# Key-value prefix states of the linear attention: six products a batch replaced by three and running sums on VectorE

## The chip, the core and the metric

The kernel runs on one core of one Trainium2 chip. The metric is the time of one execution on the device, in microseconds; the median of three runs before the change is 250.63 us (250.4 to 252.49). Engines are called TensorE (PE in the profile, its weight loads PEld), VectorE (DVE), ScalarE (ACT), GpSimd (POOL) and SyncE (SP, which here issues DMAs).

## The reference

Four batches of 512 tokens with 128 features pass a transformer block: layer norm, a sliding-window attention and a linear attention side by side, a mixing projection, a residual, an MLP, and a linear layer with fake fp8 quantisation. What matters here is the linear attention. It has 16 heads of 8 features and goes through each batch in four chunks of 128 tokens:

```python
def step(carry, inp):
    S, z = carry
    qi, ki, vi = inp
    A = jnp.einsum('bhce,bhde->bhcd', qi, ki) * tril
    num = jnp.einsum('bhce,bhef->bhcf', qi, S) + jnp.einsum('bhcd,bhdf->bhcf', A, vi)
    den = jnp.einsum('bhce,bhe->bhc', qi, z) + A.sum(-1)
    o = num / (den[..., None] + 1e-06)
    S = S + jnp.einsum('bhce,bhcf->bhef', ki, vi)
    z = z + ki.sum(2)
    return ((S, z), o)
```

The state (S, z) that chunk n uses is the sum of the key-value products of the chunks before it. Chunk 0 needs none; chunks 1, 2 and 3 need the sums over one, two and three chunks.

## The kernel before

Each engine runs a program written out by hand; the engines meet at semaphores only. The work is laid out in steps `s`, from -7 to 57. A batch has 14 window tiles (`NT`), and step `s` handles the exponential of tile `s`, the row maxima of tile `s + 7` (`LEAD`) and the product with the values of tile `s - 2` (`LAG`). Linear tiles, and the preparation of the next batch, are put into fixed steps by the tables `LIN_AT` and `PREP`. Batch 0 is prepared ahead of step 0, where VectorE works through the row maxima of seven tiles before the first exponential tile.

The loop on TensorE, in a step: score tile for the exponential (`exp_scores`, L452), score tile for the maxima (`max_scores`, L434), product with the values (`window_out`, L492, and `lin_out`, L507), linear score tile (`lin_scores`, L471), then preparation (among it `key_values`, L391), the state product (`state_out`, L519) and the turns (L528, L535). The score tiles share two PSUM buffers, `sc0` and `sc1`, taken in turn: a new one waits for whoever reads the tile two before it. The maxima's tile is read by VectorE (`top`, L1477), the exponential's by ScalarE (L1113), the linear one by ScalarE (L1120). GpSimd masks what ScalarE wrote (L965 and L967 for window tiles, L973 for linear ones). The products with keys, turns and projections go through two other PSUM buffers, `misc0` and `misc1`, again in turn.

The key-value states of a batch are computed once, in `key_values` (step -3 for batch 0, step 11 of the batch before for the others). The keys of a chunk are the weights, the values and a column of ones the moving operand, 16 x 9 = 144 columns. The three prefix sums are three regions of one PSUM buffer, each accumulated there: chunk 0 goes to regions 0, 1 and 2, chunk 1 to regions 1 and 2, chunk 2 to region 2. A product mixes all heads, so `states` on VectorE (L1436), one step later, multiplies each region by `own`, which is 1 where row and column belong to the same head, and writes `state` in SBUF. In step 12 VectorE's order is: `states`, the maxima of the tile (`top`), the split of finished maxima (L1490, L1491), and the normalisation of a finished block comes ahead of the maxima of the next tile (L1498, L1501). `state` is read by `state_out` from the second window tile of a block on, several steps later.

`step(ins)` on VectorE makes the instruction raise a semaphore and VectorE wait for it before the next one.

Of the kernel before, what the change touches and what calls it, by code (L numbers as in the profile page):

```python
# [7 lines left out]
E = 8  # L8
C = 128
# [20 lines left out]
ALU = mybir.AluOpType  # L30
# [11 lines left out]
def attention_block_kernel(nc, x, g1, b1, Wqkv_a, bqkv_a, Wp_a, bp_a, Wqkv_s, bqkv_s, Wo_s, bo_s,  # L42
                           Wo, bo, gm, bm, W1, b1m, W2, b2m, ffn_w, ffn_b, out):
    B, L, D = x.shape
    N = L // C
# [43 lines left out]
    with ExitStack() as ctx:  # L89
        def sb(name, shape, dt=F32):  # L90
            return ctx.enter_context(nc.sbuf_tensor(name, shape, dt))
# [59 lines left out]
        k_nat = sb("k_nat", [P, L])  # L151
        v = [sb(f"v{k}", [P, N, 2, VLEN]) for k in range(2)]
        state = [sb(f"state{k}", [P, N - 1, H, VP]) for k in range(2)]
# [121 lines left out]
        def misc_of(use):  # L275
            return misc[misc_no[use] % 2]
# [7 lines left out]
        def wait_misc_full(eng, use):  # L284
            eng.wait_ge(misc_full, misc_no[use] + 1)
# [4 lines left out]
        def misc_free(use):  # L290
            return misc_drained[misc_no[use] % 2]
# [7 lines left out]
        def wait_misc_drained(eng, use):  # L299
            eng.wait_ge(misc_free(use), misc_no[use] // 2 + 1)  # L300
# [21 lines left out]
        def _(pe):  # L322
            def open_misc(use):
                u = misc_no[use] = len(misc_no)
                if u >= 2:
                    pe.wait_ge(misc_drained[u % 2], u // 2)
                return misc[u % 2]
# [54 lines left out]
            def key_values(b):  # L382
                wait_misc_drained(pe, ("kT", b))
                wait_misc_drained(pe, ("v0", b))
                wait_misc_drained(pe, ("v1", b))
                m = open_misc(("kv", b))
                w = H * (E + 1)
                for c in range(N - 1):
                    vals = v[b % 2][:, c, 1, VP:VP + H * VS].rearrange("p (h f) -> p h f", f=VS)[:, :, 0:E + 1]
                    for r in range(c, N - 1):  # L390
                        ins = nc.tensor.matmul(m[:, r * w:(r + 1) * w], k_nat[:, c * C:(c + 1) * C], vals,  # L391
                                               start=(c == 0 and r == 0), stop=(c == r), skip_group_check=True)
                ins.then_inc(misc_full, 1)

            def prepare(b, s):
                if s == PREP["xT"]:
                    turn_tokens(b)
                for i in (KA, QA, KS, QS):
                    if s == PREP[i]:
                        project(b, i)  # L400
                for k in range(2):
                    if s == PREP[f"v{k}"]:
                        values(b, k)
                if s == PREP["kT"]:
                    turn_keys(b)
                if s == PREP["kv"]:
                    key_values(b)
# [282 lines left out]
            m = open_misc(("xT", 0))  # L690
            for n in range(N):
                pe.wait_ge(xh_chunk, n + 1)
                ins = nc.tensor.transpose(m[:, n * C:(n + 1) * C], x1_all[:, 0, n, :], ident[:, :])
# [16 lines left out]
            for s in range(-LEAD, END + 1):  # L710
# [23 lines left out]
                if s == KV_AT:  # L734
                    key_values(0)
# [595 lines left out]
        def _(dve):  # L1331
            steps = [0]

            def step(ins):
                steps[0] += 1
                ins.then_inc(dve_step, 1)
                dve.wait_ge(dve_step, steps[0])
# [93 lines left out]
            def states(b):  # L1431
                use = ("kv", b)
                wait_misc_full(dve, use)
                w = H * (E + 1)
                for r in range(N - 1):
                    ins = nc.vector.tensor_tensor(state[b % 2][:, r, :, 0:E + 1],  # L1436
                                                  misc_of(use)[:, r * w:(r + 1) * w].rearrange("p (h f) -> p h f", h=H),
                                                  own[:, :, :], ALU.mult)
                ins.then_inc(misc_free(use), 1)

            def prepare(b, s):
                for i in (QS, KS):
                    if s == PREP[i] + 1:
                        elu_begin(b, i)
                    if s == PREP[i] + 3 and i == QS:
                        elu_end(b, i)
                if s == PREP["v0"] + 1:
                    values(b, 0)
                if s == PREP["kv"] + 1:
                    states(b)  # L1450
# [166 lines left out]
            for s in range(-LEAD, END + 1):  # L1617
# [10 lines left out]
                if s == KV_AT + 1:  # L1628
                    dve.wait_ge(own_ready, 2 * G)
                    states(0)  # L1630
# [103 lines left out]
```

## Time and profile before

| | |
|---|---|
| median of three runs | 250.63 us (250.4, 250.63, 252.49) |
| the profiled execution | 251.74 us |
| its span on the core | 250.0 us |
| mean granted TensorE clock | 0.986 of full |
| TensorE, VectorE, ScalarE, GpSimd busy | 87%, 75%, 70%, 62% |

The span is the time from the first to the last instruction in the trace; the execution's own time is 1.74 us longer. Times in rows of the trace are counted from the start of the span. The busy share of TensorE includes the overlap of pipelined matmuls, so it is not a measure of how full it is. A float32 matmul stands in the trace as two weight loads and two matmuls.

### The profile page before, as it was taken

How to read it: one execution, taken by the hardware profiler on the slowest of the kernel's cores; microseconds unless marked ns; L12 is line 12 of the kernel's file. 1: busy time of each engine (PE TensorE's matmuls, PEld its weight loads, DVE VectorE, ACT ScalarE, POOL GpSimd, SP SyncE). 2: the span in 40 equal slices, each digit the busy share in tenths (PEclk: the TensorE clock that was granted, in tenths of full speed). 3: DMA queues.
4: the chain of work that ended last, by engine and by line, in shares of the span. 5: the costliest groups of instructions: out<-in, count | busy, mean ns of one | idle time of the engine just before them, and what ended most of it. 6: DMA issues, size and time to landing. Idle time of an engine off the chain costs nothing. (4 is left out here: it accounts for less than half of the span.)

```text
span 250.0 us, 8422 instructions
## 1 busy us (share of the span) xinstructions
PE 218.6 (87%) x3237; PEld 149.6 (60%) x3241; DVE 187.1 (75%) x832; ACT 173.8 (70%) x301; POOL 155.0 (62%) x203
## 2 busy tenths in 40 slices
PE   4997866698979997998998889979889998999994
PEld 4854433365656754755675557657657765589764
DVE  6867998466986749599665677987776999989433
ACT  4379183878889788777587776777776899744630
POOL 8132601696889959737977775599867697021054
PEclk9999799999999999999799999999999999999999
DMA  5727471444055106202510350054000050001012
GB/s 148 199 64 205 108 204 40 117 115 125 2 159 150 41 16 183 75 4 62 151 49 16 96 142 25 4 132 129 5 4 5 4 173 3 1 0 45 0 43 86
DMA packets 26274, 19.56 MB, mean 78 GB/s; under 512 B 4469, under 2 KB 26106, under 8 KB 26234
## 3 DMA queue, kind: packets, MB, share of 16 engines
q1 hardware_dynamic: 24786, 18.88, 27.6%
q8 instruction: 26, 0.43, 0.7%
q10 hardware_dynamic: 1448, 0.14, 0.5%
q14 instruction: 14, 0.11, 0.2%
HBM read 3.42 MB, written 1.05 MB: 18 GB/s over the span
## 5 line engine op out<-in xcount | busy, mean ns | idle before, releaser
L1477 DVE CUSTOM_DVE_ANT_0 masked_s<-sc,mask_band 128x192 bf16<-128x192 f32 x192 | 56.9, 352 | 13.1 <-PE sc L434 12.8
L1113 ACT ACTIVATE pe_ring<-sc 128x1024 f32<-128x1024 f32 x56 | 57.5, 1027 | 10.0 <-PE sc L452 9.6
L965 POOL TENSOR_SCALAR_AFFINE_SELECT pe_ring<-pe_ring 128x512 f32<-128x512 f32 x48 | 30.6, 637 | 23.8 <-ACT pe_ring L1113 23.7
L1120 ACT ACTIVATE pl_ring<-sc 128x1024 f32<-128x1024 f32 x32 | 32.8, 1025 | 14.1 <-PE sc L471 14.1
L973 POOL TENSOR_SCALAR_AFFINE_SELECT pl_ring<-pl_ring 128x1024 f32<-128x1024 f32 x32 | 35.0, 1093 | 9.4 <-ACT pl_ring L1120 9.3
L492 PE MATMUL acc<-pe_ring,v 128*32 128x128 f32 x896 | 36.5, 281 | 0.0
L967 POOL TENSOR_SCALAR_AFFINE_SELECT pe_ring<-pe_ring 128x512 f32<-128x512 f32 x48 | 33.2, 693 | 0.0
L452 PE MATMUL sc<-stack 64*128 64x128 bf16 x448 | 22.3, 219 | 4.2 <-DVE maxc L1477 4.1
L492 PEld LDWEIGHTS acc<-pe_ring,v 128*32 128x32 f32 x896 | 21.3, 110 | 7.4 <-issue 0.9
L452 PEld LDWEIGHTS sc<-stack 64*128 64x128 bf16 x448 | 12.8, 94 | 18.4 <-issue 17.8
L434 PE MATMUL sc<-stack 64*64 64x192 bf16 x384 | 17.4, 257 | 5.2 <-DVE maxc L1477 4.0
L1477 DVE DVE_READ_ACCUMULATOR2_ANT maxc<- 128x1 f32 x256 | 21.2, 83 | 0.0
L507 PE MATMUL acc<-pl_ring,v 128*32 128x128 f32 x512 | 20.3, 277 | 0.0
L943 POOL TENSOR_TENSOR parts<-rest,parts 128x512 bf16<-128x512 f32 x16 | 18.6, 1164 | 1.3
L471 PE MATMUL sc<-stack 64*128 64x128 bf16 x256 | 12.7, 219 | 6.2 <-ACT pe_ring L1113 5.9
L365 PE MATMUL misc<-xT,w_cols 128*128 128x512 f32 x32 | 16.9, 620 | 0.8 <-ACT stack L1048 0.8
L941 POOL CAST parts<-rest 128x512 bf16<-128x512 f32 x16 | 10.2, 636 | 11.8 <-DVE rest L1385 9.1
L630 PE MATMUL sc<-stack,w 128*128 128x512 f32 x32 | 15.3, 604 | 0.7 <-ACT stack L1231 0.7
L471 PEld LDWEIGHTS sc<-stack 64*128 64x128 bf16 x256 | 7.2, 94 | 14.5 <-ACT pe_ring L1113 11.7
L507 PEld LDWEIGHTS acc<-pl_ring,v 128*32 128x32 f32 x512 | 15.0, 112 | 0.1
L434 PEld LDWEIGHTS sc<-stack 64*64 64x64 bf16 x384 | 7.0, 105 | 12.6 <-DVE maxc L1477 6.5
L1477 DVE CUSTOM_DVE_ANT_0 masked_s<-sc,mask_win 128x128 bf16<-128x128 f32 x64 | 14.1, 285 | 0.0
(199 smaller groups left out, 462.6 us busy)
## 6 DMA issues: line engine op xcount, KB each, us to landing
stack<-parts SPq DMA_DIRECT2D x96, 128.0 KB, 2.5
stack<-zeros SPq DMA_DIRECT2D x11, 128.0 KB, 2.9
rest<-L_attn_x SPq DMA_DIRECT2D x4, 256.0 KB, 3.9
xn_all<-L_attn_x SPq DMA_DIRECT2D x3, 256.0 KB, 4.3
out<-phi_q SPq DMA_DIRECT2D x3, 256.0 KB, 2.3
w<-L_attn_W SPq DMA_DIRECT2D x2, 256.0 KB, 3.7
xn_all<-L_attn_x SPq DMA_DIRECT2D x4, 64.0 KB, 1.9
stack<-c_cols SPq DMA_DIRECT2D x16, 16.0 KB
```

What stands on the lines that cost most here:

```text
L434: ins = nc.tensor.matmul(dst[64 * z:64 * z + 64, o:o + BAND], q[s * ROWS:(s + 1) * ROWS, h, t:t + 64], k[s * ROWS:(s + 1) * ROWS, h, t - C ...
L452: ins = nc.tensor.matmul(dst[:, s * 512 + o:s * 512 + o + C], k[s * ROWS:(s + 1) * ROWS, h, key * C:(key + 1) * C], q[s * ROWS:(s + 1) * R ...
L471: ins = nc.tensor.matmul(dst[:, o:o + C], k[s * ROWS:(s + 1) * ROWS, 4 * tau + j, n * C:(n + 1) * C], q[s * ROWS:(s + 1) * ROWS, 4 * tau + ...
L492: ins = nc.tensor.matmul(a[32 * ct:32 * ct + 32, u * C:(u + 1) * C], v[b % 2][:, key, 0, o:o + 32], p[:, src:src + C], start=first_in(U, c ...
L507: ins = nc.tensor.matmul(a[32 * j:32 * j + 32, 256 + u * C:256 + (u + 1) * C], v[b % 2][:, n, 1, o:o + 32], p[:, u * 512 + j * C:u * 512 + ...
L943: pool.tensor_tensor(parts[i][:, 2, :], rest[i][:, :], parts[i][:, 1, :], ALU.subtract)\
L965: pool.affine_select(out=prev, in_=prev, pattern=[[0, 4], [-1, C]], compare_op=ALU.is_gt, fill=0.0, base=0, channel_multiplier=1)
L967: pool.affine_select(out=cur, in_=cur, pattern=[[0, 4], [1, C]], compare_op=ALU.is_ge, fill=0.0, base=0, channel_multiplier=-1).then_inc(e ...
L973: pool.affine_select(out=p, in_=p, pattern=[[0, 8], [1, C]], compare_op=ALU.is_ge, fill=0.0, base=0, channel_multiplier=-1).then_inc(lin_m ...
L1113: nc.scalar.activation(dst, src, ACT.Exp).then_inc(sc_free(use), 1)
L1120: nc.scalar.activation(pl_ring[:, lt % RL, :], sc_of(use)[:, :], ACT.Copy).then_inc(sc_free(use), 1)
L1477: ins = nc.vector.tensor_tensor_reduce(out=masked_s[:, g % 2, o:o + w], in0=sc_of(use)[:, o:o + w], in1=mask, scale=1.0, scalar=2 * NEG, o ...
```

## The change

TensorE now computes each chunk's product once, into its own region: three products a batch, each a group by itself. VectorE masks the three regions as before, then adds region 0 to region 1 and region 1 to region 2, in `state` in SBUF. As each addition reads what the instruction before it wrote, VectorE waits for itself ahead of each. The release of the PSUM buffer moves from the last multiplication to the last addition. Nothing else moves; the order of all other instructions is as it was.

```diff
@@ key_values (TensorE)
                 for c in range(N - 1):
                     vals = v[b % 2][:, c, 1, VP:VP + H * VS].rearrange("p (h f) -> p h f", f=VS)[:, :, 0:E + 1]
-                    for r in range(c, N - 1):
-                        ins = nc.tensor.matmul(m[:, r * w:(r + 1) * w], k_nat[:, c * C:(c + 1) * C], vals,
-                                               start=(c == 0 and r == 0), stop=(c == r), skip_group_check=True)
+                    ins = nc.tensor.matmul(m[:, c * w:(c + 1) * w], k_nat[:, c * C:(c + 1) * C], vals,
+                                           start=True, stop=True)
                 ins.then_inc(misc_full, 1)
@@ states (VectorE)
                     ins = nc.vector.tensor_tensor(state[b % 2][:, r, :, 0:E + 1],
                                                   misc_of(use)[:, r * w:(r + 1) * w].rearrange("p (h f) -> p h f", h=H),
                                                   own[:, :, :], ALU.mult)
+                step(ins)
+
+                for r in range(1, N - 1):
+                    ins = nc.vector.tensor_tensor(state[b % 2][:, r, :, 0:E + 1], state[b % 2][:, r, :, 0:E + 1],
+                                                  state[b % 2][:, r - 1, :, 0:E + 1], ALU.add)
+                    if r < N - 2:
+                        step(ins)
                 ins.then_inc(misc_free(use), 1)
```

## Rows read from the trace of the kernel before

**Rows 1.** Timeline, batch 0: start, length (us), engine, line, tiles [idle before <- releaser].

```profile
38.07 0.73 DVE L1436 TENSOR_TENSOR state<-misc,own 128x144 f32<-128x144 f32 x3
...
39.94 0.17 DVE L1490 TENSOR_SCALAR c_parts<-maxc 128x16 bf16<-128x16 f32 x1
...
40.05 0.40 PE L452 MATMUL sc<-stack 64*128 64x128 bf16 x8 [0.72 <-DVE maxc L1477]
40.15 0.18 DVE L1491 SCALAR_TENSOR_TENSOR c_parts<-maxc,c_parts 128x16 bf16<-128x16 f32 x1
```

**Rows 2.** Timeline, around the products and states of batch 1.

```profile
77.98 1.79 PE L391 MATMUL misc<-v,k_nat 128*128 128x144 f32 x12
...
79.66 0.47 ACT L1129 ACTIVATE acc_s<-acc,eps_col 128x256 f32<-128x256 f32 x1
...
79.80 0.74 DVE L1436 TENSOR_TENSOR state<-misc,own 128x144 f32<-128x144 f32 x3 [2.17 <-PE misc L391]
79.87 1.09 POOL L973 TENSOR_SCALAR_AFFINE_SELECT pl_ring<-pl_ring 128x1024 f32<-128x1024 f32 x1
...
80.14 1.03 ACT L1113 ACTIVATE pe_ring<-sc 128x1024 f32<-128x1024 f32 x1
...
80.45 0.35 DVE L1477 CUSTOM_DVE_ANT_0 masked_s<-sc,mask_band 128x192 bf16<-128x192 f32 x1
...
82.73 0.36 DVE L1498 RECIPROCAL rden<-misc 128x32 f32<-128x32 f32 x1 [0.25 <-PE misc L528]
...
84.57 0.08 DVE L1477 DVE_READ_ACCUMULATOR2_ANT maxc<- 128x1 f32 x1
...
84.95 0.36 PE L434 MATMUL sc<-stack 64*64 64x192 bf16 x8
```

**Rows 3.** View of line L391: durations in ns min/median/max, first and last start.

```profile
L391 PE MATMUL misc<-v,k_nat x48: 287/288/395, 35.5 to 171.3; 128*128 128x144 f32 x48
```

**Rows 4.** View of one line, for three VectorE lines: ns min/median/max.

```profile
L1520 DVE TENSOR_TENSOR wq<-k_nat,xT x1: 294/294/294, 212.0 to 212.0; 128x128 bf16<-128x128 f32 x1
...
L1491 DVE SCALAR_TENSOR_TENSOR c_parts<-maxc,c_parts x16: 174/538/553, 33.2 to 195.9; 128x16 bf16<-128x16 f32 x16
...
L1415 DVE TENSOR_TENSOR rest<-phi_k,parts x4: 687/941/978, 25.8 to 167.4; 128x512 f32<-128x512 f32 x4
```

**Rows 5.** Timeline, VectorE and GpSimd at 69 us.

```profile
69.08 1.09 POOL L973 TENSOR_SCALAR_AFFINE_SELECT pl_ring<-pl_ring 128x1024 f32<-128x1024 f32 x1 [0.60 <-ACT pl_ring L1120]
...
69.56 1.15 DVE L1415 TENSOR_TENSOR rest<-phi_q,parts 128x512 f32<-128x512 f32 x1 [0.44 <-ACT parts L1074]
```

**Rows 6.** Busy GpSimd in a stretch: length, busy (instructions), clock, DMA share, GB/s.

```profile
35.90:41.50 5.60, 0.07 (x1) 1.00 0.33 95
```

**Rows 7.** Timeline, around the states of batches 2 and 3.

```profile
126.07 1.09 POOL L973 TENSOR_SCALAR_AFFINE_SELECT pl_ring<-pl_ring 128x1024 f32<-128x1024 f32 x1 [0.29 <-ACT pl_ring L1120]
...
126.69 0.74 DVE L1436 TENSOR_TENSOR state<-misc,own 128x144 f32<-128x144 f32 x3 [1.95 <-PE misc L391]
...
171.61 0.74 DVE L1436 TENSOR_TENSOR state<-misc,own 128x144 f32<-128x144 f32 x3 [0.94 <-PE misc L391]
171.78 1.09 POOL L973 TENSOR_SCALAR_AFFINE_SELECT pl_ring<-pl_ring 128x1024 f32<-128x1024 f32 x1
...
171.94 1.02 ACT L1113 ACTIVATE pe_ring<-sc 128x1024 f32<-128x1024 f32 x1 [0.39 <-PE sc L452]
```

**Rows 8.** Busy TensorE in a stretch, columns as in rows 6.

```profile
120.00:121.00 1.00, 1.00 (x21) 0.50 0.59 176
```

**Rows 9.** Timeline, TensorE: the same program steps in batches 1 and 2.

```profile
118.96 0.47 PE L452 MATMUL sc<-stack 64*128 64x128 bf16 x8 [0.76 <-DVE maxc L1477]
...
122.81 0.40 PE L452 MATMUL sc<-stack 64*128 64x128 bf16 x8
...
165.21 0.40 PE L452 MATMUL sc<-stack 64*128 64x128 bf16 x8 [0.76 <-DVE maxc L1477]
...
167.82 0.40 PE L452 MATMUL sc<-stack 64*128 64x128 bf16 x8
```

## The prediction

> **What bounds the kernel now.** I read the page's busy shares first: none of the four engines reaches 90% of the span, so the end is set by a chain that passes from one to another. The chain of waits reaches back only over the last few us, where the change has nothing; so I went to the timeline around each of the four places where the key-value products run, and asked what waits there. The reader is to see two situations. In batch 0, before the first exponential tile, TensorE waits for VectorE: the first score tile of the exponential pass starts at 40.05 after 0.72 us of waiting for the row-maximum pass (L1477) to give its PSUM buffer back, and VectorE, whose busy time is nearly gapless there, is what it waits for [rows 1]. In batches 1 to 3 the chain goes ScalarE (exponential tile) to TensorE and back, and VectorE has slack: it sits idle 2.17 us in front of the state multiplication, waiting for the very products that the change shortens [rows 2].
>
> **What is removed.** The line of the products has 48 matmul records, 12 a batch, two for each of six float32 products [rows 3]. Twelve take 1.79 us [rows 2], the last one alone about 0.288 [rows 3], so one record adds (1.79 - 0.288) / 11 = 0.137 us. Three products fewer are six records: 0.82 us of TensorE per batch, 3.3 us in all. That is the most that the removal can give.
>
> **What is added.** Per batch two VectorE additions of 128x144 float32, both inputs in SBUF, and two more waits of VectorE for itself. The nearest addition-like row with both inputs in SBUF is 128x128 at 294 ns [rows 4]; the 16 further columns, at the rate found below for batch 1 (512 columns in 0.54 us), add 0.02: 0.31 us. Its bounds are 0.17 us (16 columns wide, L1491 [rows 4]) and 0.69 us (the 512-wide L1415 at its shortest [rows 4]). The gap that a self-wait leaves is 0.03 us (L1490 starts at 39.94 and lasts 0.17, L1491 starts at 40.15 [rows 1]). Today the three multiplications occupy 0.65 us before the next instruction starts, though the last ends at 0.74 (79.80 and 80.45 [rows 2]), since an unwaited successor starts early. With the waits it is 0.74 + 0.03 + 0.31 + 0.03 + 0.23 (the second addition up to where its successor may start) = 1.34 us, against 0.65: **0.69 us more of VectorE per batch**, 0.4 to 1.3 by the bounds, when nobody disturbs the additions. The Trainium skill (VectorE: DVE Perf Modes, section The DRAIN you can't avoid) says that a VectorE instruction starts only when the pipe is empty, so that a semaphore in between costs nothing. By that rule the batch would cost 2 x 0.31 = 0.62 us; the rows of this case, with a successor 0.09 us early, decide for 0.69.
>
> **Batch 0.** GpSimd does nothing from 35.9 to 41.5 (0.07 us busy) [rows 6], so the additions are undisturbed. VectorE's chain runs from the multiplications (38.07) through two row-maximum passes to the buffer TensorE waits for. Products that end 0.82 us earlier help nobody: TensorE then waits longer for the same VectorE, and the multiplications started without waiting. All later work hangs on that first exponential tile. Cost: +0.69 us, fully on the path.
>
> **Batch 1.** TensorE reaches the next score tile 0.82 us sooner, but ScalarE, which must take it, is busy with copies: L1129 starts at 79.66 and its successor may start about 0.37 later (0.47 long, less 0.1, the overlap of VectorE's unwaited instructions, taken for ScalarE too), at 80.03, where the exponential now starts at 80.14 [rows 2]. So only 0.1 us of the 0.82 arrives; the rest becomes TensorE idle time. VectorE's multiplications now start at 79.80 - 0.82 = 78.98 and end at 79.72; the additions follow. Undisturbed, the next maximum pass would start at 78.98 + 1.34 = 80.32, still earlier than today's 80.45.
>
> But they are disturbed. VectorE's instruction with two SBUF inputs that meets a running GpSimd instruction ends only behind it: L1415 (512 wide) started at 69.56 while GpSimd ran from 69.08 to 70.17, and ended at 70.71, 0.54 us after it [rows 5], where 0.69 us is its shortest whole length [rows 4]. L1491 is 174 ns alone, 538 ns in the median [rows 4]. So I take: held until GpSimd's instruction ends, then 0.54 x 144 / 512 = 0.15 us for 144 columns. A second consequence: a GpSimd instruction already queued goes between the two additions. The Trainium skill (SBUF — State Buffer, section Who interferes with whom) states this as an exclusive lock: a VectorE instruction with two SBUF inputs contends with a GpSimd instruction that reads SBUF, and the later one fully blocks. By that rule, the trace agrees; without the lock the time would be that of the first rival below.
>
> In batch 1 GpSimd is in one L967 that ends about 79.92, with L973 right behind it, at 79.87 to 80.96 [rows 2]. Addition one is ready at 79.75, is held to 79.92, ends at 80.07; L973 slides by 0.15 to 81.11; addition two is held behind it and ends about 81.27, and the next maximum pass starts at 81.20, **0.75 us later than today**. The slack behind it: VectorE idles 0.25 us before L1498 (82.73), and its next maximum pass ends at 84.65 where TensorE needs the buffer at 84.95 [rows 2]: 0.55 us. So 0.75 - 0.55 = +0.2 us, and the 0.1 gained on ScalarE is lost with it.
>
> **Batch 2.** GpSimd runs one L973 from 126.07 to 127.16 [rows 7], then has nothing. Addition one waits for its end, 127.31; addition two is free; the maximum pass starts about 127.57, 0.22 later than today's 127.34 (0.65 behind 126.69 [rows 7]), inside the slack. ScalarE's arrangement is that of batch 1: -0.1 us.
>
> **Batch 3.** ScalarE idled 0.39 us before its exponential at 171.94 [rows 7], so up to 0.49 us could be gained. But L973 runs at 171.78 to 172.87, between the additions [rows 7]: the second one ends at about 173.17 and the pass starts at 173.10 where it started 0.65 after 171.61, at 172.26: 0.84 later. Minus the slack 0.55: +0.3 us, and no gain.
>
> **Sum**, against the profiled execution: +0.69 + 0.2 - 0.1 + 0.3 = +1.1 us. That execution took 251.74 us, of which 250.0 are span; after: 252.8 and 251.1. The median of the three runs is 250.63, 1.1 below the profiled one; I put the same difference on it: **251.7 us**.
>
> **The rivals.**
> *Additions not held, or their lateness absorbed.* If GpSimd does not hold a strided 144-column addition, or VectorE wins the turns, batches 1 to 3 give back 0.1 + 0.1 + 0.49 and batch 0 costs 0.69: 0.0, so 250.6 us. For: 2.17 us of idle time before the multiplications [rows 2]. Against: of the 16 L1491 at least half are held, as the median of 538 ns says [rows 4]. Chance 0.18.
>
> *TensorE's time counts.* TensorE is the busiest engine; if its 0.82 us were on the path in batches 1 to 3 and only batch 0 paid, the sum is 0.69 - 2.46 = -1.8: 248.8 us; without batch 0's cost, 247.3. Against: ScalarE has no idle time before 80.14. Chance 0.04.
>
> *The slower side: the lateness is passed on.* One mechanism, at L1490/L1491 behind the late maximum pass: L1491 reads two SBUF inputs, and with the pass 0.75 us late they meet the next L973 (1.09 us) instead of a gap. It decides once the pass is about 0.85 us late: at the 0.75 us of batch 1 the split is issued just ahead of GpSimd's next linear mask. Then L1498, the token turn and the next pass are all a further 0.6 to 0.9 late, beyond any slack. Three batches at 0.8 plus 0.69: +3.1, 253.7 us. Chance 0.08.
>
> *TensorE's clock.* The granted clock is 0.50 of full (1.2 instead of 2.4 GHz) in 120 to 121 us [rows 8]; before it TensorE had waited 0.76 us for VectorE [rows 9]. The same piece of program takes 122.81 - 118.96 = 3.85 us there and 167.82 - 165.21 = 2.61 us in the next batch at the full level [rows 9]: 1.2 us for one fall. The change makes idle time on TensorE and shifts phases, so it can add a fall (batch 0 has most idle time): 1.1 + 1.2, 252.9 us, chance 0.11; or remove one: 250.5 us, chance 0.09. The Trainium skill (TensorE: Matmul & The Clock Gate, section What's actually happening) says that the throttled level is the default and activity releases it. By that rule idle time added is a risk; here the trace agrees in that the half level stands behind a wait, though the same wait 46 us later (165.21) has no fall behind it.
>
> **Numbers.** Forecast 0.50. The range 250.1 to 253.3 covers it with its bounds (0.4 to 1.3 for batch 0, 0 to 0.5 for each of the others), the first rival and both clock cases; outside stay the TensorE case (0.04), most of the slower one (0.07) and some spread of a run (the three runs shown lie 2.1 us apart). One per cent is 2.5 us, about what a measurement of this kernel can tell: faster by more, below 248.1, 0.03; slower by more, above 253.1, 0.12 (0.07 from the passed-on case, 0.05 from an added clock fall); within, 0.85.
>
> **What would show it.** Right: 24 matmul records on the products' line, 0.97 us a batch; eight additions, two of about 0.31 us in batch 0, and at least three of the other six at 0.4 us or more, ending just behind a GpSimd instruction; the first exponential score tile about 0.7 us later than 40.05; TensorE's idle time up by about as much as its busy time fell. Wrong: additions at 0.31 us beside running GpSimd instructions (first rival); exponential tiles in batches 1 to 3 that come 0.8 us closer to the products (second); L1490 or L1491 of batch 1 or 3 near 1 us (third); a further stretch at 0.50 (fourth).

## The result and the profile after

The median of seven runs of the changed kernel is 253.85 us (251.94 to 256.95). The kernel before, run beside it, came to 251.65 us (seven runs, 249.5 to 252.49), so its own median stood 1.0 us above the 250.63 us that the forecast started from. The ratio is 1.0107, 95% interval [1.0067, 1.0147]: 2.7 us slower, where +1.1 us and 251.7 us were forecast. A second measurement of twelve runs gave 1.0098 [1.0053, 1.0143]. The comparison leaves out runs that are over 1.5% above the fastest of their kernel, seven of the change's nineteen, so the ratio is smaller than the mean difference of all runs in the last table.

The profiled execution took 256.95 us, of which 254.3 are span. The page's first line, and the views of the lines that the change touches (duration in ns min/median/max, first and last start):

```profile
span 254.3 us, 8382 instructions
```

```profile
L390 PE MATMUL misc<-v,k_nat x24: 287/290/608, 36.9 to 173.2; 128*128 128x144 f32 x24
```

```profile
L1441 DVE TENSOR_TENSOR state<-state x8: 309/340/1077, 40.2 to 174.7; 128x144 f32<-128x144 f32 x8
```

The edit does what it says: 24 matmul records where 48 stood [rows 3], and eight additions, the shortest at 309 ns.

To see where the time went I cut the span at instructions that both kernels have: the row-maximum pass of the fourth score tile (M3) and the exponential tiles on ScalarE, numbered from E0. The table is worked out from the starts of these instructions in the two traces.

| stretch (us) | before | after | difference |
|---|---|---|---|
| start to M3 (nothing of the change in it) | 35.85 | 37.26 | +1.41 |
| M3 to E0 (batch 0's states) | 4.64 | 5.33 | **+0.69** |
| E0 to E1 | 4.23 | 5.11 | +0.88 |
| E1 to E11 | 31.86 | 31.85 | -0.01 |
| E11 to E17 (batch 1's states) | 18.51 | 18.38 | -0.13 |
| E17 to E25 | 28.38 | 28.39 | +0.01 |
| E25 to E31 (batch 2's states) | 18.10 | 17.98 | -0.12 |
| E31 to E39 | 26.70 | 26.67 | -0.03 |
| E39 to E43 (batch 3's states) | 11.33 | 12.95 | **+1.62** |
| E43 to the end | 70.43 | 70.36 | -0.07 |

The start belongs to no variant: M3 stood anywhere from 33.5 to 37.3 us in the fourteen profiles of this study. E0 to E1 is the clock (below). What is left, 0.69 - 0.13 - 0.12 + 1.62 and -0.1 of small change, is **+2.0 us that the change brings by its timing alone, in this profile**. A second profile of the same kernel (experiment 8) gives +2.9: there batch 2 costs 0.69 us as well.

**Batch 0.** Timeline of VectorE and TensorE (start, length, engine, line, tiles, idle before and its releaser):

```profile
39.48 0.73 DVE L1435 TENSOR_TENSOR state<-misc,own 128x144 f32<-128x144 f32 x3
40.25 0.66 DVE L1441 TENSOR_TENSOR state<-state 128x144 f32<-128x144 f32 x2
40.82 0.35 DVE L1483 CUSTOM_DVE_ANT_0 masked_s<-sc,mask_band 128x192 bf16<-128x192 f32 x1
```

```profile
42.16 0.40 PE L451 MATMUL sc<-stack 64*128 64x128 bf16 x8 [0.66 <-DVE maxc L1483]
```

From the multiplications to the next pass it is 40.82 - 39.48 = 1.34 us, as worked out, and TensorE waits for the same pass as before [rows 1].

**Batch 1.** The additions and what comes behind them, VectorE and GpSimd:

```profile
82.79 1.42 DVE L1441 TENSOR_TENSOR state<-state 128x144 f32<-128x144 f32 x2
82.83 1.21 POOL L972 TENSOR_SCALAR_AFFINE_SELECT pl_ring<-pl_ring 128x1024 f32<-128x1024 f32 x1
82.98 1.03 ACT L1112 ACTIVATE pe_ring<-sc 128x1024 f32<-128x1024 f32 x1
...
84.13 0.35 DVE L1483 CUSTOM_DVE_ANT_0 masked_s<-sc,mask_band 128x192 bf16<-128x192 f32 x1
...
84.67 0.63 POOL L966 TENSOR_SCALAR_AFFINE_SELECT pe_ring<-pe_ring 128x512 f32<-128x512 f32 x1
...
85.35 0.17 DVE L1496 TENSOR_SCALAR c_parts<-maxc 128x16 bf16<-128x16 f32 x1
...
85.56 0.17 DVE L1497 SCALAR_TENSOR_TENSOR c_parts<-maxc,c_parts 128x16 bf16<-128x16 f32 x1
85.60 1.10 POOL L972 TENSOR_SCALAR_AFFINE_SELECT pl_ring<-pl_ring 128x1024 f32<-128x1024 f32 x1 [0.30 <-ACT pl_ring L1119]
```

The second addition is held until GpSimd's L972 is over (82.83 + 1.21 = 84.04) and ends 0.17 us later, at 84.21. The pass starts 1.15 us behind the exponential of its step, where it was 0.31 (80.45 and 80.14, [rows 2]): 0.84 late. And then the lateness is paid back. The split (L1496, L1497) starts in the gap between GpSimd's L966, over at 85.30, and L972, at 85.60. It takes 0.17 and 0.17 us. Before the change the same two met a running L967:

```profile
81.68 0.22 DVE L1490 TENSOR_SCALAR c_parts<-maxc 128x16 bf16<-128x16 f32 x1
81.82 0.64 POOL L967 TENSOR_SCALAR_AFFINE_SELECT pe_ring<-pe_ring 128x512 f32<-128x512 f32 x1
81.93 0.55 DVE L1491 SCALAR_TENSOR_TENSOR c_parts<-maxc,c_parts 128x16 bf16<-128x16 f32 x1
```

**Batch 3.** The same piece of program, and what hangs on it:

```profile
174.15 1.04 ACT L1112 ACTIVATE pe_ring<-sc 128x1024 f32<-128x1024 f32 x1
174.33 1.48 DVE L1441 TENSOR_TENSOR state<-state 128x144 f32<-128x144 f32 x2
174.49 1.16 POOL L972 TENSOR_SCALAR_AFFINE_SELECT pl_ring<-pl_ring 128x1024 f32<-128x1024 f32 x1
...
175.73 0.34 DVE L1483 CUSTOM_DVE_ANT_0 masked_s<-sc,mask_band 128x192 bf16<-128x192 f32 x1
...
176.85 1.08 POOL L972 TENSOR_SCALAR_AFFINE_SELECT pl_ring<-pl_ring 128x1024 f32<-128x1024 f32 x1
176.96 1.01 DVE L1496 TENSOR_SCALAR c_parts<-maxc 128x16 bf16<-128x16 f32 x1
...
177.91 1.26 POOL L949 TENSOR_TENSOR x_all<-xn_all,b_mix 128x512 f32<-128x512 f32 x1
...
178.00 1.21 DVE L1497 SCALAR_TENSOR_TENSOR c_parts<-maxc,c_parts 128x16 bf16<-128x16 f32 x1
...
179.51 0.42 DVE L1507 TENSOR_TENSOR nat<-misc,rden 128x256 f32<-128x256 f32 x1
...
179.99 0.44 PE L534 MATMUL misc<-ident,nat 128*128 128x128 f32 x2 [1.31 <-DVE nat L1507]
```

Counted from E39, the exponential of this step (E40) comes 0.51 us earlier than before (3.17 against 3.68), since ScalarE had been waiting for TensorE there [rows 7]; the pass comes 0.75 later (4.75 against 4.00). So the pass stands 1.58 us behind the exponential where it was 0.32 (172.26 and 171.94), 1.26 late, and GpSimd's masks go with ScalarE. The split misses the gap: L972 starts at 176.85, the split's first half at 176.96, and it is held for 1.01 us. GpSimd's next instruction (L949, 1.26 us) goes in between and holds the second half for 1.21 us. That is 2.2 us for two instructions of 16 columns that take 0.34 us alone, and TensorE waits 1.31 us for the normalisation behind them. 0.51 us are gained at E40 and 2.13 lost from there to E43: +1.62.

**Batch 2** has additions of 615 and 309 ns and no such meeting in this profile; its pass is 0.68 us behind the exponential. A fall of the clock at 122.1 us stands just ahead of it, and batch 2 looks different without it (experiment 8).

### The profile page after: what moved, and what is told of

It is laid out like the page before. It is cut to its first block and busy times, and to the rows that moved or that the text cites. A ratio compares the mean times of both kernels' runs of the same rounds, so it can differ in the third digit from the quotient of the medians.

```text
span 254.3 us, 8382 instructions
## 1 busy us (share of the span) xinstructions
PE 220.1 (87%) x3213; PEld 148.7 (58%) x3217; DVE 190.6 (75%) x840; ACT 173.3 (68%) x301; POOL 154.9 (61%) x203
## 5 line engine op out<-in xcount | busy, mean ns | idle before, releaser
L972 POOL TENSOR_SCALAR_AFFINE_SELECT pl_ring<-pl_ring 128x1024 f32<-128x1024 f32 x32 | 35.1, 1096 | 10.6 <-ACT pl_ring L1119 10.4
L966 POOL TENSOR_SCALAR_AFFINE_SELECT pe_ring<-pe_ring 128x512 f32<-128x512 f32 x48 | 33.1, 690 | 0.0
L365 PE MATMUL misc<-xT,w_cols 128*128 128x512 f32 x32 | 18.1, 661 | 0.8 <-ACT stack L1047 0.8
L958 POOL TENSOR_SCALAR_AFFINE_SELECT pe_ring<-pe_ring 128x1024 f32<-128x1024 f32 x8 | 8.7, 1090 | 10.2 <-ACT pe_ring L1112 10.2
```

Source lines behind the costliest of these rows:

```text
L966: pool.affine_select(out=cur, in_=cur, pattern=[[0, 4], [1, C]], compare_op=ALU.is_ge, fill=0.0, base=0, channel_multiplier=-1).then_inc(e ...
L972: pool.affine_select(out=p, in_=p, pattern=[[0, 8], [1, C]], compare_op=ALU.is_ge, fill=0.0, base=0, channel_multiplier=-1).then_inc(lin_m ...
```

## The experiments

Each kernel ran beside the kernel before, twelve times (2, 11 and 12 six times); the stretches are of its one profile. "The ramp" is the stretch M3 to E0.

**1. Three products, no additions** (the prefix sums are left out).

```diff
-                for r in range(1, N - 1):
-                    ins = nc.vector.tensor_tensor(... ALU.add)
```

> Three products, no additions: the sums of the chunks are left out, so the states are those of single chunks. Theory A (VectorE's additions cost: 0.69 us in front of the first exponential tile, and in batch 3 the additions and the split behind them held by GpSimd, 1.6 us): all of the loss is gone and TensorE's gain arrives as far as ScalarE lets it, 0.1 + 0.1 + 0.5 us; against before -0.3% (0.996 to 1.000). Theory B (TensorE's idle time lets its clock fall once more, about 1 us, whatever VectorE does): the three missing products leave the same idle time ahead of the first exponential tile, so a mean granted clock near 0.971 as in the changed kernel, and +0.1 to +0.4% against before.

Measured: 0.9999 [0.9962, 1.0036]. Ramp 4.64, as before; batch 3's stretch 10.83, 0.50 less than before, all of it at E40 (3.17 us behind E39, as in the change); the rest of the stretches within 0.15. So the gift of the three products is 0.5 us in batch 3 and 0.1 in batch 1; the mean clock is 0.981, as before. The change's loss needs the additions.

**2. Six products and the additions on top** (each state then holds more than its sum).

```diff
+                    for r in range(c, N - 1):   # as before
+                # and L1438 to L1444 of the change
```

> Six products as before and the additions on top (the states then hold too much of the early chunks). Theory A: batch 0 costs 0.69 us as in the change; in batches 1 to 3 the additions start 0.82 us later than in the change, so the next row maxima are at least 0.7 us late each and up to 1.7 where GpSimd holds an addition: +1.0 to +1.8% (2.5 to 4.5 us) against before. Theory B: TensorE is as busy ahead of the first exponential tile as before, so no added fall: a mean clock near 0.986 and only what VectorE adds, +0.3 to +0.5%.

Measured: 1.0123 [1.0079, 1.0166]. Ramp 5.33; E25 to E31 20.15 (+2.05), E39 to E43 13.38 (+2.05). Without the shorter products the split is caught in batch 2 too, for the same 2 us. With the shorter products batch 2 is clear in the change's first profile and loses 0.69 us in its second.

**3. The sums read from PSUM.** Regions 1 and 2 are masked in place in PSUM, and the additions have one input there and one in SBUF.

```diff
-                for r in range(N - 1):
-                    ins = nc.vector.tensor_tensor(state[..r..], misc[..r..], own, ALU.mult)
+                for r in reversed(range(N - 1)):
+                    dst = regions[r] if r else state[b % 2][:, r, :, 0:E + 1]
+                    ins = nc.vector.tensor_tensor(dst, regions[r], own[:, :, :], ALU.mult)
...
-                    ins = nc.vector.tensor_tensor(state[..r..], state[..r..],
+                    ins = nc.vector.tensor_tensor(state[..r..], regions[r],
                                                   state[..r - 1..], ALU.add)
```

> The change, with regions 1 and 2 masked in place in PSUM and the additions taking that input from PSUM: as many instructions and waits, but no VectorE addition with two SBUF inputs. Theory A: no addition is held (all about 0.31 us), batch 3's split is on time, only the 0.69 us of batch 0 less the 0.1 to 0.5 of each later batch is left: 0.998 to 1.003 against before, about 1.5 us faster than the change. If the loss is not GpSimd's hold but the additions' length, or the clock: as the change, 1.007 to 1.015.

Measured: 1.0014 [0.9981, 1.0047]. The view of the additions' line:

```profile
L1441 DVE TENSOR_TENSOR state<-misc,state x8: 308/309/310, 36.8 to 170.0; 128x144 f32<-128x144 f32 x8
```

and the timeline of batch 3:

```profile
169.69 0.65 DVE L1441 TENSOR_TENSOR state<-misc,state 128x144 f32<-128x144 f32 x2
169.85 1.09 POOL L972 TENSOR_SCALAR_AFFINE_SELECT pl_ring<-pl_ring 128x1024 f32<-128x1024 f32 x1
```

All eight additions take 308 to 310 ns, also beside a running GpSimd instruction, where those with both inputs in SBUF took up to 1077. Batch 3's stretch is 11.64 (+0.31) instead of 12.95. With the hold off the additions, 1.3 of batch 3's 1.62 us are gone. The split there still meets GpSimd, though the pass is only 0.75 us behind the exponential: its halves take 0.66 and 1.07 us, which costs 0.8 us after the 0.51 gained. The ramp stays at 5.33.

**4. The change, batch 0's states moved from step -2 to step 0.**

```diff
-                if s == KV_AT + 1:
+                if s == 0:
```

> The change, with batch 0's states (multiplications and additions) moved two steps later on VectorE, behind the row maxima of tile 6 and so behind what the first exponential tile waits for. Theory A: the 0.69 us of the additions and the 0.65 us of the multiplications leave the front of the first exponential tile: 1.3 us faster than the change, +0.5% against before; batches 1 to 3 as in the change. Theory B: the mean clock stays near 0.971 or rises, because TensorE waits 1.3 us less there; with one fall less it is a further 1 us faster, about level with before.

Measured: 1.0068 [1.0027, 1.011]. The ramp falls to 4.00, 1.33 less than in the change: the 1.34 us of multiplications and additions have left it. Batch 3 keeps its 12.94.

**5. The kernel before, its batch 0 states moved in the same way.**

> The kernel before, with batch 0's state multiplications moved two steps later on VectorE, behind what the first exponential tile waits for. If VectorE is on the path there: the first exponential tile 0.65 us earlier behind the row maxima of tile 3 (4.0 instead of 4.64 us), 0.08 given back on the next tile, so 0.997 to 0.998 against before. If another wait takes its place: 1.000.

Measured: **0.9934 [0.9901, 0.9966]**, 249.64 us: faster than both kernels. Ramp 4.00 (-0.64), and no stretch behind it moves by more than 0.2. That accounts for 0.64 us, as expected. The ratio gives 1.65: 0.4 fewer falls of the clock (table below) may be part of the rest, and no stretch behind M3 shows it. The experiment shows that the three multiplications already stood on the path ahead of the first exponential.

**6. Late states, sums from PSUM, batch 3 as before** (edits 3, 4 and 7 together).

> Three products with sums taken from PSUM in batches 0 to 2, batch 0's states two steps later, batch 3 as before. Terms from the other traces: -0.64 + 0.08 in front of the first tiles, -0.12 and -0.12 in batches 1 and 2, 0 in batch 3: -0.8 us, 0.995 to 0.998 against before. If the additions in batch 0 at their later place reach the projection behind the same PSUM buffer, up to 0.7 us of it is given back: 1.000.

Measured: 0.9985 [0.9949, 1.002]. Ramp 4.00, batch 3 at 11.33. Behind E43 it is 72.50 instead of 70.43: 1.2 us of that are at a fall of the clock at 178.6 us, and 0.9 stand behind the last VectorE instruction. The ratio is a little above what was expected, and does not beat experiment 5.

**7. The change in batches 0 to 2, batch 3 as before.**

```diff
+                    if b == B - 1:
+                        for r in range(c, N - 1):
+                            ins = nc.tensor.matmul(m[:, r * w:(r + 1) * w], ...)   # as before
+                        continue
...
+                if b == B - 1:
+                    ins.then_inc(misc_free(use), 1)
+                    return
```

> The change in batches 0 to 2; batch 3 with six products and no additions, as before. If the 1.62 us of batch 3 come from the additions there being held by GpSimd and the split behind them: this stretch (fourth tile of window step 39 to 43) back at 11.3 us, and 1.6 us faster than the change, 1.000 to 1.003 against before. If they come from an earlier phase shift of the whole program: as the change, 13 us in that stretch.

Measured: 1.0095 [1.0054, 1.0135]. Batch 3's stretch is back at 11.32, and still the ratio has hardly moved. This contradicts the table above as the whole cause: by it 0.44 us (0.69 - 0.25) of timing would be left, and 2.4 us were measured. Part of the answer is timing that the table does not have. E25 to E31 takes 18.78 here, where it was 18.10 before and 17.98 in the change's first profile, and no fall of the clock lies in it. Batch 2's additions take 467 and 1076 ns, the pass is 1.31 us behind the exponential, and the second half of the split is held for 999 ns. So 1.2 us of timing are left.

**8. The change once more**, beside 5, 6 and 7.

> The changed kernel itself, unaltered, beside the others on one chip. If the extra falls of TensorE's clock in its first runs (mean granted clock 0.971 in most, against 0.978 to 0.986 before) belong to the change: again near 0.971 and 1.010 or more. If they belong to how those runs happened to start: clocks of 0.978 to 0.986 as in the kernel before, and the deterministic terms alone, 0.69 - 0.13 - 0.12 + 1.62 = 2.1 us: 1.006 to 1.010.

Measured: 1.0098 [1.0053, 1.0143], mean granted clock of the twelve runs 0.969. Its profile (257.1 us of span) repeats the ramp of 5.33 and the meeting in batch 3, where the split's halves take 1.02 and 1.21 us, and it has experiment 7's meeting in batch 2 (E25 to E31 is 18.79):

```profile
127.11 1.60 DVE L1441 TENSOR_TENSOR state<-state 128x144 f32<-128x144 f32 x2
127.31 1.03 ACT L1112 ACTIVATE pe_ring<-sc 128x1024 f32<-128x1024 f32 x1
127.39 1.16 POOL L972 TENSOR_SCALAR_AFFINE_SELECT pl_ring<-pl_ring 128x1024 f32<-128x1024 f32 x1
...
129.85 0.17 DVE L1496 TENSOR_SCALAR c_parts<-maxc 128x16 bf16<-128x16 f32 x1
...
129.93 1.09 POOL L972 TENSOR_SCALAR_AFFINE_SELECT pl_ring<-pl_ring 128x1024 f32<-128x1024 f32 x1
130.06 0.98 DVE L1497 SCALAR_TENSOR_TENSOR c_parts<-maxc,c_parts 128x16 bf16<-128x16 f32 x1
```

What differs from the first profile ahead of this place is where the clock fell: at 75.4 us, just ahead of batch 1's states, and not at 122. The profiles with the change in batches 1 and 2 fall into two kinds by it. With a fall just ahead of batch 2 and none ahead of batch 1 (the change's first profile, experiments 4 and 10) the pass stands 1.14 or 1.15 us behind the exponential in batch 1 and 0.68 in batch 2, and both escape. With the fall just ahead of batch 1 and none ahead of batch 2 (the second profile, 7 and 11) it is 0.68 and then 1.31 or 1.32, and batch 2 is caught for 0.7 us. That the fall's place is the cause is inferred from these six profiles; no run moved the fall alone.

### The clock

What is left over in experiment 7 beyond these 1.2 us goes with the granted clock. Every trace has stretches in which TensorE runs at the lower of its two levels, 1.2 GHz instead of 2.4 (0.50 of full). Each lasts about 3.4 us: 8 us at 0.79 are 8 x 0.21 x 2 = 3.4. In a span of 250 us one lowers the mean clock by 3.4 / 2 / 250 = 0.0068, so each run's mean clock counts them, also in the runs without a trace. (It counts them behind the last product too, where they cost nothing: experiment 7's profile has its fourth at 250.7 us of 252.2.) Every profile has a first one at 24 to 28 us, ahead of M3. Windows of TensorE (length, busy and instructions, granted clock, DMA share, GB/s), experiment 7 first and then the change in batch 0 alone (experiment 9):

```profile
72.00:80.00 8.00, 7.81 (x147) 0.79 0.57 150
92.00:124.00 32.00, 28.49 (x512) 1.00 0.33 87
...
164.00:171.00 7.00, 6.65 (x115) 0.76 0.54 146
```

```profile
72.00:80.00 8.00, 6.67 (x120) 0.79 0.62 165
92.00:124.00 32.00, 28.53 (x493) 1.00 0.29 78
146.00:151.00 5.00, 4.49 (x73) 1.00 0.44 116
164.00:171.00 7.00, 5.89 (x124) 1.00 0.54 142
```

Experiment 7 has one more, at 165.4 us. E31 to E39, where it lies, takes 28.24 instead of 26.70: 1.5 us for that one. In the change's first profile one begins just ahead of the ramp and one behind it, at 43.6 us (windows of TensorE):

```profile
36.00:41.00 5.00, 4.25 (x34) 0.66 0.48 137
43.00:48.00 5.00, 4.25 (x40) 0.66 0.30 82
```

The second is the +0.88 of E0 to E1; the first shows no loss, as the ramp is 5.33 us with or without it. The change's second profile has two late ones, at 147.1 and 181.2 us, and pays 1.6 and 1.25 us there. So what a fall costs depends on its place. The last four kernels ask which part of the change brings further ones on.

**9. The change in batch 0 alone. 10. In batches 1 and 2 alone.** (As in 7, with `b > 0` and `b in (0, B - 1)` for `b == B - 1`.)

> The change in batch 0 alone; batches 1 to 3 keep six products and no additions. Timing theory (only the stretches count): the first exponential tile comes 5.33 us after the row maximum of the fourth score tile instead of 4.64, nothing else moves: +0.69 us, ratio 1.003. Clock theory R (the longer wait of TensorE in the ramp of batch 0 brings on further falls of its clock later in the kernel): the mean granted clock of the runs sinks from about 0.980 towards 0.972 and the ratio is 1.006 to 1.010. Clock theory S (the falls come from the later batches' fewer products): clock 0.980, ratio 1.003.

> The change in batches 1 and 2 alone; batches 0 and 3 as before. Timing theory: the ramp stands at 4.64 us and the tail batch at 11.33 us; batches 1 and 2 give 0.25 us back: ratio 0.999. Clock theory S (fewer products and held additions in the later batches bring on further falls): mean clock 0.972 or less, ratio 1.004 to 1.008. Clock theory R (it is the ramp): clock 0.980, ratio 0.999.

Measured: 1.004 [0.9997, 1.0082] and 0.9997 [0.9965, 1.0029]; mean clocks 0.978 and 0.983. Each stretch of 9 and 10 is as the timing theory has it (ramp 5.34 and 4.64). Neither half by itself brings the further falls, or the meeting in batch 2: 9 has no additions there, and in 10 the fall stays at 117.5 us.

**11 and 12. Experiment 7 with the products repeated** three, two and one times, which gives TensorE its six again, in batch 0 (11) or in batches 1 and 2 (12).

```diff
+                    for _ in range(N - 1 - c if b == 0 else 1):
                         ins = nc.tensor.matmul(m[:, c * w:(c + 1) * w], ..., start=True, stop=True)
```

> The change in batches 0 to 2, batch 3 as before (the variant that came to 1.0095 at a mean clock of 0.972), with batch 0's three products issued three, two and one times over, so that TensorE has six again there; the result is the same. Timing theory: 0.69 us late in the ramp, 0.25 us back in batches 1 and 2: ratio 1.002, whatever the fillers. If TensorE's idle time in batch 0's ramp is what brings on the further falls, the mean clock goes back to 0.980 and the ratio to 1.002; if not, clock 0.972 and 1.008 to 1.010 as without fillers.

> The change in batches 0 to 2, batch 3 as before, with the three products of batches 1 and 2 issued three, two and one times over; batch 0 with three products. If the idle time that the removed products leave in batches 1 and 2 brings on the further falls, the mean clock goes back to 0.980 and the ratio to about 1.004 (0.69 us in the ramp and, as TensorE's time comes back, up to 0.25 us more); if it is the ramp, clock 0.972 and 1.008 to 1.010.

Measured: 11 gives 1.0148 [1.0089, 1.0207] at a mean clock of 0.972; 12 gives 1.0117 [1.0061, 1.0173] at 0.981. Fillers in batch 0 move no stretch by more than 0.2 us against experiment 7, and leave the clock where it was. With fillers in batches 1 and 2 the mean clock is back, but they also bring experiment 2's meeting in batch 2: E25 to E31 is 20.15 (+2.05), which makes up its ratio (the expectation missed that).

All kernels in one table. "Timing" adds up what a kernel's profile shows at the places where it differs from the kernel before: the ramp (+0.69 or -0.64), batch 1 (-0.13 where the change is in it, since a fall in E1 to E17 hides it in most profiles), batch 2 and batch 3; the change has two profiles. "Span" is the difference of the mean span of all its runs to that of the kernel before beside it (us); "more falls" is the difference of the mean clocks over 0.0068. The nineteen runs of the change are taken together and compared with the 249.4 us and 0.980 of the kernel before in the later measurements.

| kernel | timing | span | mean clock | more falls |
|---|---|---|---|---|
| the change (19 runs) | +2.0, +2.9 | +3.4 | 0.970 | 1.5 |
| 7, batch 3 as before | +1.2 | +2.5 | 0.972 | 1.2 |
| 11, 7 with fillers in batch 0 | +1.2 | +2.7 | 0.972 | 1.2 |
| 12, 7 with fillers in 1 and 2 | +2.6 | +2.0 | 0.981 | -0.1 |
| 9, batch 0 alone | +0.7 | +0.9 | 0.978 | 0.3 |
| 10, batches 1 and 2 alone | -0.2 | -0.8 | 0.983 | -0.4 |
| 2, six products and additions | +4.7 | +3.5 | 0.985 | -0.7 |
| 3, sums from PSUM | +0.8 | +0.6 | 0.982 | -0.1 |
| 4, states 0 late | +0.9 | +1.3 | 0.982 | -0.2 |
| 6, late, PSUM, batch 3 as before | -0.9 | +0.2 | 0.980 | 0.0 |
| 1, no additions | -0.6 | -0.4 | 0.981 | -0.1 |
| 5, before, states 0 late | -0.6 | -1.5 | 0.983 | -0.4 |

The nine kernels whose clock is about that of before come out within 1.2 us of their timing, in the mean 0.2 below it. 7 and 11, with 1.2 further falls each, lie 1.3 and 1.5 us above theirs, about what one fall costs in the traces. The change lies 1.4 us above the timing of its first profile and 0.5 above that of its second. So its 3.4 us are 2.0 to 2.9 us of timing and 0.5 to 1.4 that go with 1.5 further falls; two profiles cannot divide them more closely. Nor is all of the rest shown to be the clock: in three of the fourteen profiles (the change's second, 7 and 6) the stretch from the last VectorE instruction to the end takes 4.0, 4.0 and 3.4 us where it takes 2.5 in the others, and no run shows why.

What brings the further falls on stays open. In these runs they are seen in full only where the later ramp meets three products and additions from SBUF in batches 1 and 2: 9 (0.3), 10, 3 and 4 each have one part less. TensorE's idle time in batch 0 is not needed for them (11). That in batches 1 and 2 may be (12), but 11 and 12 are six runs each, 12 moved batch 2's timing as well, and 3, which leaves TensorE the same three products, has no further falls.

## Why the prediction was wrong, step by step

- **Products**: 0.137 us a record and 0.97 us a batch were forecast; six records took 1.03 us in batch 1, 0.76 less than the 1.79 before. Right within 0.06. Little of it arrives: experiment 1 gives 0.5 us in batch 3 and 0.1 in batch 1.
- **Additions**: 0.31 us forecast, 309 ns measured. Of the six in batches 1 to 3, three were long in the first profile (1077, 615, 1077 ns), the "at least three" of the list. The tail behind GpSimd's end is 0.17 us, 0.15 forecast. The Trainium skill (SBUF — State Buffer, section Who interferes with whom) has an operation with two SBUF inputs contend with a GpSimd instruction that reads SBUF, by an exclusive lock. The traces agree: the 309 ns became 1077. Experiment 3 shows the other side: with one input in PSUM the additions were never held.
- **Batch 0**, +0.69 us: measured 0.69.
- **Batch 1**, +0.2: measured -0.13. The pass came 0.84 us late (0.75 forecast). The step "the slack behind it is 0.55 us" was mis-sized: it left out that the split moves too. It left the hold of L967 (0.22 + 0.55 us) for a gap (0.17 + 0.17), 0.43 us of further slack.
- **Batch 2**, -0.1: measured -0.12 in the first profile and +0.69 in the second. The hit is luck: it holds where a fall of the clock stands just ahead of the batch, as in the trace that the prediction was read from, and in seven of the eight profiles with the longer ramp that fall stands at 73 to 75 us instead.
- **Batch 3**, +0.3: measured **+1.62**. This is the step that failed. Its form was "0.84 later, minus the slack 0.55, and no gain". The pass did come 0.75 later. But the 0.49 us to be gained on ScalarE arrived in full (0.51), and that put GpSimd's masks earlier and so under the split: what the prediction set to nothing made 0.51 of the 1.26 us. That the meeting hangs on it is argued from these rows; no run kept the delay and took the gain away. No slack can be subtracted once the split meets L972. The rival "the lateness is passed on" had this mechanism, with its point of decision (0.85 us late) and its price (0.6 to 0.9; measured 2.13 from E40 to E43), but for three batches at once and with a chance of 0.08. Its sign came: L1496 and L1497, which are L1490 and L1491 of before, took 1.01 and 1.21 us in batch 3. It decides batch by batch. In the traces with additions from SBUF, a pass up to 1.15 us behind the exponential left the two halves at 0.34 to 0.62 us together, and one 1.31 to 1.81 us behind made them 1.2 to 2.2. That is no rule for every batch, as experiment 3's batch 3 was caught at 0.75. The text's own numbers for batches 1 and 3 (0.75 and 0.84 late) stood near its point of decision (0.85), so the rival deserved a much larger chance.
- **Clock**: the added-fall rival (0.11) was right in kind, and was put as an alternative, where it came on top. One fall was priced at 1.2 us; the traces show 1.2 to 1.6 in the later batches, 1.1 at 75 us and 0.9 behind E0. That a fall's place may also decide which batch is caught was in no part of the prediction.
- **The base**: the median of three runs that the forecast stood on was 1.0 us lower than that of seven.
- **Two sums of the text** do not come out of its own terms, and neither carries the forecast. The second rival's 247.3 us needs four batches of 0.82 us; with its three it is 248.2. Batch 3's 173.17 takes over 0.15 us of sliding from batch 1, where its own rows give 0.09.

Together: 2.0 us of timing in one profile and 2.9 in the other against 1.1 forecast, further falls of the clock, and the base. The sign was forecast, the chance of 0.12 for "slower by over 1%" was too small.

## What to carry to other kernels

Before an instruction with two SBUF inputs is added to VectorE beside a busy GpSimd, ask for every such instruction behind it whether its new place is a gap or another hold: a delay of about 0.8 us got a split out of a hold in one batch (0.4 us of slack gained) and into two in another (2.1 us lost). Look at more than one profile: batch 2 escaped in one and was caught in the other, with the same kernel. With one input in PSUM the additions were never held. And look at what stands ahead of the first tile: in the kernel before, moving work that nobody needs yet behind the first exponential shortened the ramp by 0.64 us (experiment 5), and its median was 249.64 us beside 250.87.

## What the runs showed of the hardware

- Two halves of a split, 16 columns each, took 2.2 us instead of 0.34 behind two GpSimd instructions: the second GpSimd instruction went in between them.
- With 0.7 us of delay in the ramp, a later fall of the clock came 20 to 45 us earlier. The second fall lies at 73 to 75 us in the seven profiles with a ramp of 5.33 us and the clock at full in it (72 to 80 us at 0.79 above), and at 97 to 120 us in the six with 4.64 or 4.00. The change's first profile, with two further falls at 36.8 and 43.6 us, is the exception: its next is at 122.1. The traces do not tell why.
- The earlier place by itself cost nothing: in experiment 9 E1 to E11 and E11 to E17 are 1.1 us longer and E17 to E25 1.5 us shorter than before. With the change in batch 2 it did: the pass came 1.31 us behind the exponential instead of 0.68, and batch 2 took 0.7 us more (experiments 7, 8 and 11).
